# A graph layer and a routed mixture of experts: how the rows are normed, their logits made and their experts chosen

## The chip, the core and the metric

The kernel runs on one core of one Trainium2 chip. The metric is the device time of one launch in microseconds (us); less is better. "Before" is the kernel as it stands, "after" the one with the change.

## What is computed

`x` has 6250 rows (nodes) of 256 numbers. First comes a graph attention layer with four heads of 64: each row becomes its old value plus, per head, a weighted sum over its incoming edges divided by the sum of the weights. Then each row is normed (mean and variance over the 256) and goes through a layer of 8 experts, two of which are chosen by the largest of 8 logits. The part that the change touches, cut from the reference:

```python
def _layernorm(x, axis=-1, eps=1e-05):
    m = jnp.mean(x, axis=axis, keepdims=True)
    v = jnp.var(x, axis=axis, keepdims=True)
    return (x - m) / jnp.sqrt(v + eps)
...
x = x + _L0_gnn_ref(_layernorm(x, axis=-1), L0_gnn_W, L0_gnn_att, src, dst)
x = x + _L0_ffn_ref(_layernorm(x, axis=-1)[None], L0_ffn_Wr, ...)[0]
...
logits = xt @ Wr + br                       # xt: the normed row, Wr: 256 x 8
top_p, top_idx = jax.lax.top_k(jax.nn.softmax(logits, axis=-1), 2)
weights = top_p / top_p.sum(axis=-1, keepdims=True)
...                                         # xt is normed once more for the experts
```

## The kernel before, in words

The program is a chain of blocks. A block ends on all engines before the next begins: `constants`, `nodes_and_plan` (from line 103), `aggregate` (from 600), `route` (from 1071), `slot_table` (from 1360) and `experts` (from 1499). Rows are kept as 49 tiles (`NT`) of 128, one row a partition; `K["x2"]`, called `X`, holds all of them in SBUF, and `K["acc"]` the undivided sums of the four heads with the four sums of weights in the last columns (`D:ZW`).

**`route`** works on seven chunks of seven tiles (`C = 7`). VectorE takes the reciprocals of all sums of weights at once (L1177, L1179). Then, per chunk: VectorE divides, one operation a head over 7 x 64 columns (L1187); GpSimd adds the result to `X` (L1172), after which SP stores the chunk of `X` to DRAM (L1155); VectorE takes the statistics of each tile (L1192), their mean and variance (L1199), and in five operations of seven columns the inverse of the variance and that of the second norm (L1201 to L1210); ScalarE takes the two roots (L1301, L1302); VectorE norms the tiles into `xt` (L1220). The order of VectorE's work is written out: divide the next chunk, statistics of this chunk, then norm the one before.

For each normed tile TensorE turns it in two halves into PSUM (`rtps`, L1336), and ScalarE copies it from there into `xT` (L1309) and scales `xt` into `xnorm` for the experts (L1310). When four, then three tiles are turned, TensorE multiplies with the router's weights as the loaded operand (128 x 8) and the tiles as the moving one (512, then 384 columns, L1343). The logits come out as 8 rows. ScalarE copies them (L1315), TensorE turns them back, seven small transposes (L1351), and ScalarE copies the chunk's logits into `lg` (L1318). Only then does TensorE start the next chunk. SP stores the chunk's `xnorm` in one transfer (L1148); there is one `xnorm` buffer, free again when that transfer has landed.

After the seventh chunk VectorE works out the choices for all 49 tiles at once, in operations of 392 columns that each wait for the one before (the helper `after`): bias (L1244), twice the largest logit and its index (L1246 to L1254), the marks of both choices (`both`, L1256), a mask for the last tile (L1259). TensorE counts, with a triangular matrix and with ones (L1356, L1357), while ScalarE takes the exponential for the gates (L1325) and VectorE makes the gates (L1265 to L1267). VectorE then copies the counts (L1269), adds them up over the tiles in eight scans, one an expert (L1271), finds each expert's first slot (L1272 to L1277), each row's two slots (L1279 to L1286), and from the ends of the experts which expert each tile of slots belongs to (`erow`, L1289 to L1292).

**`slot_table`** turns the slots into the list of tokens of each expert tile: VectorE makes one-hot matrices (L1454 to L1457), ScalarE scales one (L1484), TensorE multiplies (L1494, L1495), VectorE reads the result (from L1459). SP meanwhile loads the experts' weights (L1407). **`experts`** gathers the rows by these tokens; each of its engines reads the expert of a tile from `erow`.

Other lines that the prediction names: L806 and L808 are VectorE operations of `aggregate`, L551 a matmul and L570 a transpose of `nodes_and_plan`.

Of the kernel before, what the change touches and what calls it, by code (L numbers as in the profile page):

```python
# [10 lines left out]
I32 = mybir.dt.int32  # L11
# [1059 lines left out]
def route(nc, K, Wr, br, xnd):  # L1071
# [3 lines left out]
    HALVES = ((0, 4), (4, C))  # L1075
    with ExitStack() as ctx:
# [14 lines left out]
        rstd = sb("rrstd", [P, NT])  # L1091
        inner = sb("inner", [P, NT])
        rin = sb("rin", [P, NT])
        xt = sb("xt", [P, C, D])
        xT = sb("rxT", [P, C, D])
        xnorm = sb("xnorm", [P, C, D])
        lg = sb("lg", [P, NT, NE])
        tmp = sb("rtmp", [P, NT, NE])
        hot = [sb(f"chosen{k}", [P, NT, NE]) for k in range(2)]
        both = sb("both", [P, NT, NE])  # L1100
        place = sb("place", [P, NT, NE])
        zero = sb("rzero", [P, NT])
        top = sb("top", [P, 2, NT])
        pick = sb("pick", [P, NT])
        p2 = sb("p2", [P, NT])
        total = sb("total", [P, NT, NE])
        upto = sb("upto", [P, NT, NE])
        ntile = sb("ntile", [P, NE])
        ntileI = sb("ntileI", [P, NE], I32)
        tend = sb("tend", [P, NE])  # L1110
        base = sb("base", [P, NE])
        tmask = sb("tmask", [1, P, NE])
        trow = sb("trow", [1, P])
        tps = [ctx.enter_context(nc.psum_tensor(f"rtps{b}", [P, 512], F32)) for b in range(2)]
        lgT = sb("lgT", [NE, C, P])
        ltps = [ctx.enter_context(nc.psum_tensor(f"ltps{b}", [P, 512], F32)) for b in range(2)]
        lps = ctx.enter_context(nc.psum_tensor("lps", [P, 512], F32))
# [3 lines left out]
        tri_done = sem("tri_done")  # L1121
        ln_step = sem("rln_step")
        root = sem("rroot")
        den = sem("den")
        divided = sem("divided")
        inverted = sem("inverted")
        lgT_ready = sem("lgT_ready")
        begun = sem("logit_turns_begun")
        lgT_out = sem("lgT_out")
        x2_ready = sem("x2_ready")  # L1130
        xt_ready = sem("xt_ready")
        turned = sem("rturned")
        xT_ready = sem("rxT_ready")
        lg_ready = sem("lg_ready")
        lg_out = sem("lg_out")
# [3 lines left out]
        xn_made = sem("xn_made")  # L1139
        rin_done = sem("rin_done")  # L1140
        xn_out = sem("xn_out")
# [3 lines left out]
        def _(sp):  # L1145
            def store_normed(c):
                sp.wait_ge(xn_made, c * C + C)
                sp.dma_start(xnd[c * C * P:(c + 1) * C * P, 0:D].rearrange("(t p) d -> p t d", p=P), xnorm[:, :, :]).then_inc(xn_out, 16)  # L1148
# [4 lines left out]
            for c in range(NT // C):  # L1153
                sp.wait_ge(x2_ready, c + 1)
# [6 lines left out]
            sp.wait_ge(xn_out, 16 * (NT // C))  # L1161

        @block.gpsimd
        def _(pool):
# [3 lines left out]

            with pool.Fori(0, NT // C) as c:
                tiles = bass.ds(c * C, C)  # L1170
                pool.wait_ge(divided, c * HEADS + HEADS)
                pool.tensor_tensor(X[:, tiles, :], X[:, tiles, :], K["acc"][:, tiles, 0:D], ALU.add).then_inc(x2_ready, 1)  # L1172

        @block.vector
        def _(dve):
# [4 lines left out]
            dve.wait_ge(den, 2)  # L1180

            def divide(c):

                tiles = slice(c * C, (c + 1) * C)
                for h in range(HEADS):
                    part = K["acc"][:, tiles, h * FH:(h + 1) * FH]
                    dve.tensor_tensor(part, part, rden[:, tiles, h:h + 1].to_broadcast([P, C, FH]), ALU.mult).then_inc(divided, 1)  # L1187

            def statistics(c):
                dve.wait_ge(x2_ready, c + 1)  # L1190
                for j in range(C):
                    dve.bn_stats(stats[:, c * C + j, :], X[:, c * C + j, :]).then_inc(ln_step, 1)  # L1192

            def moments(c):

                at = slice(c * C, (c + 1) * C)
                dve.wait_ge(ln_step, c * (2 * C + 4) + C)
                for t in range(c * C, (c + 1) * C):
                    dve.bn_aggr(mv[:, t, :], stats[:, t, :]).then_inc(ln_step, 1)  # L1199
# [12 lines left out]
            def apply(c):  # L1212
                dve.wait_ge(root, c + 1)
                for j in range(C):
                    t = c * C + j

                    if c:
                        dve.wait_ge(turned, t + 1 - C)
                        dve.wait_ge(xn_made, t + 1 - C)
# [599 lines left out]
```

## Time and profile before

| | before |
|---|---|
| median of 3 runs | 2144.62 us (2144.54 to 2147.72) |
| the profiled execution, its own time | 2143.21 us |
| its span, first to last instruction | 2141.5 us |
| TensorE busy / its weight loads | 1506.3 us / 1106.1 us |
| VectorE / ScalarE / GpSimd busy | 1338.3 / 1041.4 / 1264.7 us |
| mean granted TensorE clock, share of full speed | 0.798 |

Time lies within the span unless said otherwise, counted from its start. "Busy" is the time in which an engine executes; a share of the whole span is a mean over stages that differ. Rows of a timeline give the start, the time from there to the end of the last of the group, the engine and the line; "x7" is seven instructions merged, and the bracket is the idle time before them and what ended it. PE is TensorE's matmul, PEld its weight load, DVE VectorE, ACT ScalarE, POOL GpSimd, SP the engine that issues most transfers. An instruction's duration is longer than its distance to the next one on the same engine, since they overlap at the ends.

### The profile page before, as it was taken

What the parts mean: (1) busy time and instruction counts of PE and PEld (TensorE: products, weight loads), DVE (VectorE), ACT (ScalarE), POOL (GpSimd) and SP (SyncE); (2) the same over time, 40 slices, a digit from 0 to 9 for tenths busy, and PEclk for the clock granted to TensorE, in tenths of its full rate; (3) what the DMA queues carried; (4) which work ended last, traced back from release to release, by engine and by line L of the source; (5) the groups of instructions that cost most, each with busy time, mean ns of one, the idle gap of its engine ahead of it and who ended that gap; (6) DMA issues with size and microseconds to landing.
All of it is one profiled execution on the core that took longest, in us unless ns stands there. A gap on an engine that the chain in (4) does not pass through costs nothing. (4 is left out here: it accounts for less than half of the span.)

```text
span 2141.5 us, 38466 instructions
## 1 busy us (share of the span) xinstructions
PE 1506.3 (70%) x8404; PEld 1106.1 (52%) x8405; DVE 1338.3 (62%) x3341; ACT 1041.4 (49%) x3606; POOL 1264.7 (59%) x1206
## 2 busy tenths in 40 slices
PE   7700166666667666666666564747999999999994
PEld 6600033444344344444343342225888888888883
DVE  7421656766676676777666669764666666666662
ACT  2400067667757766768566554622333333333331
POOL 5676777777777777777777733201445544544552
PEclk9955567777776766787777777855999999999997
DMA  6411456555555655644444421546233232223235
GB/s 235 141 35 61 140 151 177 160 153 168 170 151 155 181 152 153 175 117 112 109 113 111 109 57 55 169 110 262 41 49 49 47 47 47 47 48 49 49 49 139
DMA packets 144461, 243.37 MB, mean 114 GB/s; under 512 B 34379, under 2 KB 105109, under 8 KB 141766
## 3 DMA queue, kind: packets, MB, share of 16 engines
q0 software_dynamic: 65216, 145.06, 28.9%
q1 hardware_dynamic: 79142, 97.37, 13.6%
q14 instruction: 92, 0.75, 0.1%
q8 instruction: 11, 0.18, 0.0%
HBM read 185.95 MB, written 62.78 MB: 116 GB/s over the span
## 5 line engine op out<-in xcount | busy, mean ns | idle before, releaser
L954 POOL DMA_INDIRECT z<-zt,srcV x832 | 800.9, 963 | 263.8 <-issue 185.6
L1047 PE MATMUL ups<-z,hot 128*128 128x260 f32 x1664 | 631.2, 531 | 205.7 <-ACT z L972 145.9
L972 ACT ACTIVATE z<-z 128x64 f32<-128x64 f32 x2496 | 606.6, 333 | 5.3 <-ACT z L984 4.9
L1047 PEld LDWEIGHTS ups<-z,hot 128*128 128x128 f32 x1664 | 394.5, 259 | 404.9 <-DVE acc L851 230.0
L851 DVE TENSOR_TENSOR acc<-ups,acc 128x260 f32 x832 | 349.2, 420 | 236.9 <-PE ups L1047 218.4
L1578 POOL DMA_INDIRECT x2d<-y,dest x112 | 193.3, 1726 | 298.2 <-ACT y L1678 281.1
L1613 PE MATMUL hps<-exT,w 128*128 128x256 f16 x2736 | 310.1, 274 | 6.8 <-issue 5.5
L1624 PE MATMUL yps<-w,hparts 128*128 x2688 | 302.6, 273 | 0.0
L1613 PEld LDWEIGHTS hps<-exT,w 128*128 x2736 | 267.1, 98 | 43.0 <-issue 11.0
L1624 PEld LDWEIGHTS yps<-w,hparts 128*128 128x128 f16 x2688 | 263.0, 98 | 29.8
L1666 ACT ACTIVATE h<-hps,b1T 128x256 f32<-128x256 f32 x456 | 185.0, 472 | 61.5 <-PE hps L1613 45.7
L1678 ACT ACTIVATE y<-y,slot_gate 128x256 f32<-128x256 f32 x112 | 50.8, 500 | 325.8 <-DVE y L1743 325.8
L1713 DVE CAST hparts<-h 128x1024 f16<-128x1024 f32 x114 | 82.0, 720 | 165.3 <-ACT h L1666 165.3
L1588 POOL DMA_INDIRECT xs<-xnd,token x116 | 115.3, 994 | 84.5 <-POOLq L1366 49.5
L826 DVE TENSOR_TENSOR hot<-row_ps,dstV 128x512 f32<-128x512 f32 x208 | 142.9, 687 | 15.5 <-issue 7.0
L977 ACT ACTIVATE factor<-now_max 1x256 f32<-1x256 f32 x26 | 10.8, 414 | 284.7 <-DVE now_max L816 284.7
L1715 DVE TENSOR_TENSOR hparts<-h,hparts 128x1024 f16<-128x1024 f32 x114 | 139.7, 1225 | 3.9
L1017 PE MATMUL col_ps<-ident,es_cols 128*128 128x128 f32 x26 | 11.3, 435 | 113.8 <-DVE es_cols L755 113.8
L856 DVE TENSOR_TENSOR z<-z,ex_ps 128x256 f32<-128x256 f32 x208 | 84.9, 408 | 0.0
L1743 DVE SCALAR_TENSOR_TENSOR y<-yps,b2b 128x256 f32<-128x256 f32 x112 | 42.3, 419 | 48.1 <-PE yps L1624 48.1
L1017 PEld LDWEIGHTS col_ps<-ident,es_cols 128*128 128x128 f32 x26 | 4.4, 171 | 126.1 <-DVE es_cols L755 98.4
L494 POOL DMA_INDIRECT numberI<-ids,tile_ix x49 | 48.0, 980 | 35.5 <-DVE tile_ix L304 20.8
(319 smaller groups left out, 1506.4 us busy)
## 6 DMA issues: line engine op xcount, KB each, us to landing
wraw<-in_L_ffn_W_dram SPq DMA_DIRECT2D x64, 256.0 KB, 4.2
wsplit<-wparts SPq DMA_DIRECT2D x64, 256.0 KB, 3.0
w<-wsplit SPq DMA_DIRECT2D x16, 1024.0 KB, 22.8
z<-zt,srcV POOLq DMA_INDIRECT x832
x2d<-x SPq DMA_DIRECT2D x7, 896.0 KB, 6.4
xnd<-xnorm SPq DMA_DIRECT2D x7, 896.0 KB, 4.7
out_dram<-x2d SPq DMA_DIRECT2D x5, 1250.0 KB, 13.3
x<-in_x_dram SPq DMA_DIRECT2D x6, 896.0 KB, 10.1
```

Of the source, the lines that this page charges most:

```text
L826: dve.tensor_tensor(hot[:, b, :, :], iota.unsqueeze(1).to_broadcast([P, HB, P]), K["dstV"][:, bass.ds(g * GV + HB * k, HB)].unsqueeze(2).t ...
L851: dve.tensor_tensor(rows, ups[j % NB][:, 0:ZW], rows, ALU.add).then_inc(added, 1)
L856: dve.tensor_tensor(part, part, ex.unsqueeze(2).to_broadcast([P, HEADS, FH]), ALU.mult).then_inc(v_scaled, 1)
L954: pool.indirect_dma_start(out=z[:, g % 2, j, :], out_offset=None, in_=zt[:, :], in_offset=bass.IndirectOffsetOnAxis(ap=K["srcV"][:, n:n + ...
L972: ins = act.activation(part, part, ACT.Copy, scale=z[:, h, j, D + hd:D + hd + 1])
L1047: pe.matmul(ups[j % NB][:, 0:ZW], hot[:, (j // HB) % 2, j % HB, :], z[:, h, j, :], start=True, stop=True).then_inc(multiplied, 1)
L1578: pool.indirect_dma_start(out=K["x2d"][:, :], out_offset=bass.IndirectOffsetOnAxis(ap=K["dest"][:, T * n + t:T * n + t + 1], axis=0), in_= ...
L1588: pool.indirect_dma_start(out=xs[:, n % R, t, :], out_offset=None, in_=xnd[:, :], in_offset=bass.IndirectOffsetOnAxis(ap=K["token"][:, of: ...
L1613: mm = pe.matmul(out, w1[:, bass.ds(e, 1), wp, k, m * P:(m + 1) * P].rearrange("p a h -> p (a h)"), xT[:, s % B, xp, k, :], start=(q == 0) ...
L1624: mm = pe.matmul(yps[t][:, 0:D], hp[:, hpart, s % B, m, t * P:(t + 1) * P], w2[:, bass.ds(e, 1), wp, m, :].rearrange("p a d -> p (a d)"), ...
L1666: act.activation(h[:, m, :], hps[m // 2][:, (m % 2) * EP:(m % 2 + 1) * EP], ACT.Gelu, bias=b1T[:, bass.ds(e, 1), m], scale=1.0 / SC).then_ ...
L1715: dve.tensor_tensor(hp[:, 1, s % B, ms, :], h[:, ms, :], hp[:, 0, s % B, ms, :], ALU.subtract).then_inc(h_split, 1)
```

## The change

VectorE now divides, adds and writes `X` in one operation for each tile and head, 64 columns wide, with the reciprocal as a pointer scalar; GpSimd has only the triangular matrix left. ScalarE, not VectorE, norms the rows, by a scale and a bias (`shift`, minus mean times scale) that VectorE makes once a chunk. `xt` and `xT` are rings of four tiles, `xnorm` has two buffers of a chunk. Logits are made tile by tile with the turned rows as the loaded operand and the weights as the moving one, 8 columns, straight into PSUM by rows (28 tiles in one bank, 21 in another); the copies and the turning back are gone. The choices come in two parts, the first 28 tiles and the other 21. Tables of experts and tiles lie with the expert outermost, one scan replaces eight, the total of the tiles before is added by a matmul with ones, and the gates and slots come in another order. `erow` is worked out in `slot_table`, behind its one-hot matrices.

```diff
-            with pool.Fori(0, NT // C) as c:
-                tiles = bass.ds(c * C, C)
-                pool.wait_ge(divided, c * HEADS + HEADS)
-                pool.tensor_tensor(X[:, tiles, :], X[:, tiles, :], K["acc"][:, tiles, 0:D], ALU.add).then_inc(x2_ready, 1)
...
+            def add_sums(c):
+                for t in range(c * C, (c + 1) * C):
+                    for h in range(HEADS):
+                        of = slice(h * FH, (h + 1) * FH)
+                        dve.scalar_tensor_tensor(out=X[:, t, of], in0=K["acc"][:, t, of], scalar=rden[:, t, h:h + 1], in1=X[:, t, of],
+                                                 op0=ALU.mult, op1=ALU.add).then_inc(x2_ready, 1)
...
+            def shifts(c):
+                at = slice(c * C, (c + 1) * C)
+                dve.wait_ge(root, 2 * c + 1)
+                dve.scalar_tensor_tensor(out=shift[:, at], in0=mv[:, at, 0], scalar=-1.0, in1=rstd[:, at],
+                                         op0=ALU.mult, op1=ALU.mult).then_inc(shifted, 1)
+
+            add_sums(0)
             for c in range(NT // C):
+                moments(c)
                 if c + 1 < NT // C:
+                    add_sums(c + 1)
+                shifts(c)
...
+            for part, (t0, t1) in enumerate(PARTS):
+                dve.wait_ge(lg_ready, t1)
+                after(dve.tensor_tensor(lg[:, at, :], lps[part][:, 0:(t1 - t0) * NE].rearrange("p (t e) -> p t e", e=NE),
+                                        brb[:, :].unsqueeze(1).to_broadcast(some), ALU.add))
...
+            after(dve.tensor_tensor_scan(flat[0], flat[1], flat[2], 0.0, ALU.mult, ALU.add))
+            K["upto_at"] = n.n
+            after(dve.tensor_tensor(place[:, :, :], upto[:, :, :], both[:, :, :], ALU.subtract))
+            K["before_at"] = n.n
+            after(dve.tensor_tensor(pick[:, 0, :], top[:, 1, :], top[:, 0, :], ALU.subtract))
...
+            def keep(t):
+                act.wait_ge(turned, t + 1)
+                if t >= RING:
+                    act.wait_ge(lg_ready, t - RING + 1)
+                act.activation(xT[:, t % RING, :], tps[t % 2][:, 0:D], ACT.Copy).then_inc(xT_ready, 1)
+
+            for c in range(NT // C):
+                roots(c)
+                act.wait_ge(shifted, c + 1)
+                act.wait_ge(root, 2 * c + 2)
+                if c >= 2:
+                    act.wait_ge(xn_out[c % 2], c // 2 * 16)
                 for j in range(C):
+                    t = c * C + j
+                    if t >= RING:
+                        act.wait_ge(turned, t - RING + 1)
+                    act.activation(xt[:, t % RING, :], X[:, t, :], ACT.Identity, bias=shift[:, t:t + 1], scale=rstd[:, t:t + 1]).then_inc(xt_ready, 1)
+                    if t:
+                        keep(t - 1)
+                    act.wait_ge(xt_ready, t + 1)
+                    act.activation(xnorm[:, c % 2, j, :], xt[:, t % RING, :], ACT.Copy, scale=rin[:, t:t + 1]).then_inc(xn_made, 1)
+            keep(NT - 1)
...
+            def logits(t):
+                pe.wait_ge(xT_ready, t + 1)
+                part = t >= PARTS[1][0]
+                at = t - PARTS[part][0]
+                for k in range(KD):
+                    mm = pe.matmul(lps[part][:, at * NE:(at + 1) * NE], xT[:, t % RING, k * P:(k + 1) * P], wr[:, k, :],
+                                   start=(k == 0), stop=(k == KD - 1))
                 mm.then_inc(lg_ready, 1)
+
+            for t in range(NT):
+                pe.wait_ge(xt_ready, t + 1)
+                if t >= 2:
+                    pe.wait_ge(xT_ready, t - 1)
+                for k in range(KD):
+                    mm = pe.transpose(tps[t % 2][:, k * P:(k + 1) * P], xt[:, t % RING, k * P:(k + 1) * P], K["ident"][:, :])
+                mm.then_inc(turned, 1)
+                if t:
+                    logits(t - 1)
+            logits(NT - 1)
...
+            pe.wait_ge(step, K["upto_at"])
+            pe.matmul(cps[1][:, 0:NE], K["ones"][:, :], upto[:, :, NT - 1], start=True, stop=True).then_inc(counted, 1)
+            pe.matmul(cps[0][:, 0:NT * NE], tri[:, :], flat[0], start=True, stop=False)
+            pe.wait_ge(step, K["before_at"])
+            pe.matmul(cps[0][:, 0:NT * NE], K["ones"][:, :], flat[1], start=False, stop=True).then_inc(counted, 1)
...
@@ slot_table, VectorE, behind the loop over the chunks
+            after(dve.tensor_tensor(tmask[:, :, :], K["tend"][0:1, :].unsqueeze(1).to_broadcast(tw),
+                                    K["iota"][0:1, :].unsqueeze(2).to_broadcast(tw), ALU.is_le))
+            after(dve.tensor_reduce(trow[:, :], tmask[:, :, :], AX.X, ALU.add))
+            after(dve.tensor_scalar(K["erow"][:, :], trow[:, :], float(NE - 1), None, ALU.min))
             dve.wait_ge(used, NT // C)
```

## Rows read from the trace of the kernel before

**Rows 1.** The page's first line, and the first piece of the chain that ended last.
```profile
span 2141.5 us, 38466 instructions
...
1474.12 0.76 issue
```

**Rows 2.** Stretches: us, busy us of PE, PEld, DVE, ACT, POOL; clock; DMA share, GB/s.
```profile
1380.00:1390.00 10.00, 7.84 (x29) 2.57 (x28) 2.41 (x8) 6.27 (x19) 0.00 (x0) 0.83 0.42 143
```

**Rows 3.** Timeline of `route`, with ScalarE and TensorE, late chunks above all.
```profile
1306.10 1.28 ACT L1301 ACT_TABLE_LOAD   x1 [3.99 <-PEq L612]
...
1375.38 2.35 DVE L1220 TENSOR_SCALAR xt<-x,rmv,rrstd 128x256 f32<-128x256 f32 x7 [2.59 <-ACT rrstd L1301]
...
1385.57 2.35 DVE L1220 TENSOR_SCALAR xt<-x,rmv,rrstd 128x256 f32<-128x256 f32 x7 [7.84 <-ACT rrstd L1301]
...
1390.27 0.65 PE L1336 MATMUL rtps<-ident,xt 128*128 128x128 f32 x4
...
1390.82 0.38 ACT L1309 ACTIVATE rxT<-rtps 128x256 f32<-128x256 f32 x1 [0.33 <-PE rtps L1336]
...
1391.10 0.50 ACT L1310 ACTIVATE xnorm<-xt,rin 128x256 f32<-128x256 f32 x1
...
1391.50 0.37 ACT L1309 ACTIVATE rxT<-rtps 128x256 f32<-128x256 f32 x1
...
1394.46 4.73 PE L1343 MATMUL ltps<-rxT,wr 128*8 128x512 f32 x8
```

**Rows 4.** Timeline of `route`, VectorE and GpSimd: start, us, engine, line, operation.
```profile
1307.80 8.13 DVE L1187 TENSOR_TENSOR acc<-acc,rden 128x448 f32<-128x448 f32 x8
...
1316.21 3.95 POOL L1172 TENSOR_TENSOR x<-x,acc  x1 [1.83 <-DVE acc L1187]
...
1318.88 1.31 DVE L1201 TENSOR_SCALAR rvinv<-rmv 128x7 f32<-128x7 f32 x1
...
1320.99 2.18 DVE L1187 TENSOR_TENSOR acc<-acc,rden 128x448 f32<-128x448 f32 x4
...
1328.23 2.30 DVE L1220 TENSOR_SCALAR xt<-x,rmv,rrstd 128x256 f32<-128x256 f32 x7
...
1368.71 2.38 DVE L1192 BATCH_NORM_STATS2 rstats<-x 128x6 f32<-128x256 f32 x7
...
1371.73 0.17 DVE L1201 TENSOR_SCALAR rvinv<-rmv 128x7 f32<-128x7 f32 x1
```

**Rows 5.** Timeline of the choices and of the next block's first operation.
```profile
1400.76 0.57 DVE L1244 TENSOR_TENSOR lg<-lg,brb 128x392 f32<-128x392 f32 x1 [12.79 <-issue]
...
1408.56 0.23 DVE L1259 TENSOR_SCALAR both<-both,tri 128x8 f32<-128x8 f32 x1
...
1408.94 1.64 PE L1356 MATMUL rcps<-both,tri 128*128 128x392 f32 x2 [8.52 <-DVE both L1259]
...
1412.00 0.57 DVE L1269 COPY total<-rcps 128x392 f32<-128x392 f32 x1 [1.64 <-PE rcps L1357]
...
1412.60 2.33 DVE L1271 TENSOR_TENSOR_SCAN upto<-total,rzero 128x49 f32<-128x49 f32 x8
...
1420.84 1.21 DVE L1289 TENSOR_TENSOR tmask<-tend,iota 1x1024 f32<-1x1024 f32 x1
...
1424.07 1.14 DVE L1427 CAST num<-iota 128x1792 bf16<-128x1792 f32 x1 [0.53 <-PEq L1076]
```

**Rows 6.** Timeline of the aggregation, VectorE, two issues in a row.
```profile
1273.12 0.34 DVE L806 SCALAR_TENSOR_TENSOR top_max<-gflags,into,local_max 128x128 f32<-128x128 bf16 x1
...
1273.38 0.14 DVE L808 TENSOR_TENSOR now_max<-before_max,now_max 1x4 f32<-1x4 f32 x1
```

**Rows 7.** Node stage, TensorE: L551's durations (min/median/max ns); timeline of L570.
```profile
L551 PEld LDWEIGHTS sps<-steps_up,over x98: 288/333/334, 13.1 to 33.7; 112*128 112x128 f32 x98
...
34.03 1.09 PE L570 MATMUL tps<-ident,xn 128*128 128x128 f32 x4
```

**Rows 8.** Groups of instructions of the slot table, VectorE: busy, mean ns, idle before.
```profile
L1459 DVE COPY found<-scps 128x112 f32<-128x112 f32 x1 | 0.3, 274 | 8.3 <-PE scps L1495 8.3
```

More of the change, by code:

```diff
@@ L1138, in route @@
         counted = sem("rcounted")
[L1139 to L1141 removed]
+        xn_out = [sem(f"xn_out{b}") for b in range(2)]
         block = ctx.enter_context(nc.Block())
@@ L1180, in _ @@
             dve.wait_ge(den, 2)
[L1182 to L1192, printed above, removed]
+            ln = Tally()
@@ L1212, in apply @@
[L1212 to L1219, printed above, removed]
-                    dve.tensor_scalar(xt[:, j, :], X[:, t, :], mv[:, t, 0:1], rstd[:, t:t + 1],
-                                      ALU.subtract, ALU.mult).then_inc(xt_ready, 1)
-            divide(0)
+                    dve.bn_stats(stats[:, t, :], X[:, t, :]).then_inc(ln_step, ln.one())
@@ L1239, in _ @@
             whole = [P, NT, NE]
-            number = K["iota"][:, 0:NE].unsqueeze(1).to_broadcast(whole)
-            after(dve.memset(zero[:, :], 0.0))
-            dve.wait_ge(lg_out, NT // C + 1)
+            dve.memset(zero[:, :], 0.0).then_inc(step, n.one())
+            after(dve.memset(runs[:, :, :], 1.0))
+            after(dve.memset(runs[:, :, 0:1], 0.0))
             dve.wait_ge(par_in, 32)
-            after(dve.tensor_tensor(lg[:, :, :], lg[:, :, :], brb[:, :].unsqueeze(1).to_broadcast(whole), ALU.add))
@@ new lines, in _ @@
+            after(dve.tensor_tensor(base[:, :], K["tend"][:, :], ntile[:, :], ALU.subtract))
+            after(dve.tensor_scalar(base[:, :], base[:, :], float(EP), None, ALU.mult))
+            dve.wait_ge(counted, 2)
+            after(dve.tensor_tensor(place[:, :, :], cps[0][:, 0:NT * NE].rearrange("p (e t) -> p e t", t=NT),
+                                    base[:, :].unsqueeze(2).to_broadcast([P, NE, NT]), ALU.add))
+            for k in range(2):
+                dve.tensor_tensor(hot[:, k, :, :], hot[:, k, :, :], place[:, :, :].rearrange("p e t -> p t e"), ALU.mult).then_inc(step, n.one())
@@ L1265, in _ @@
+            dve.wait_ge(p2_done, 1)
+            dve.wait_ge(step, n.n)
+            for k in range(2):
+                dve.tensor_reduce(pick[:, k, :], hot[:, k, :, :], AX.X, ALU.add).then_inc(step, n.one())
+            dve.wait_ge(step, n.n)
+            dve.tensor_copy(K["slot"][:, :, 0:NT], pick[:, :, :]).then_inc(step, n.one())
             after(dve.tensor_scalar(K["gate"][:, :, 0], p2[:, :], 1.0, None, ALU.add))
@@ L1282, in _ @@
-            after(dve.tensor_tensor(place[:, :, :], place[:, :, :], base[:, :].unsqueeze(1).to_broadcast(whole), ALU.add))
-            for k in range(2):
-                after(dve.tensor_tensor(hot[k][:, :, :], hot[k][:, :, :], place[:, :, :], ALU.mult))
-                after(dve.tensor_reduce(pick[:, :], hot[k][:, :, :], AX.X, ALU.add))
-                after(dve.tensor_copy(K["slot"][:, k, 0:NT], pick[:, :]))
-            tw = [1, P, NE]
-            after(dve.tensor_tensor(tmask[:, :, :], tend[0:1, :].unsqueeze(1).to_broadcast(tw),
-                                    K["iota"][0:1, :].unsqueeze(2).to_broadcast(tw), ALU.is_le))
@@ L1321, in _ @@
-            root_of(0)
-            for c in range(NT // C):
-                chunk(c, last=c == NT // C - 1)
+                act.activation(rstd[:, at], vinv[:, at], ACT.Sqrt).then_inc(root, 1)
+                act.activation(rin[:, at], inner[:, at], ACT.Sqrt).then_inc(root, 1)
+            def keep(t):
[3 more added lines that the diff above has]
+                act.activation(xT[:, t % RING, :], tps[t % 2][:, 0:D], ACT.Copy).then_inc(xT_ready, 1)
```

186 lines of the change are left out of this document (67 added, 119 removed).

## The prediction

> **What bounds the kernel now.** I read the chain of waits first, then the timeline from the end of the aggregation to the first expert, then what TensorE and ScalarE do in one chunk. The chain explains nothing before the first gather of the experts and is TensorE from there to the end [rows 1]. The stages are separate blocks, each beginning when every engine has left the one before, so a microsecond cut from `route` is a microsecond of the kernel, provided that the end of that block moves. The page's own shares (TensorE 70%) are an average over stages and say nothing of this one.
>
> `route` has two parts. In the first, 1307.8 to 1400.8, seven chunks go through sums, statistics, transposes and logits. In the second, 1400.8 to 1424.1, VectorE alone works out the choices. In the late chunks nothing is full: of 10 us TensorE is busy 7.84, ScalarE 6.27, VectorE 2.41 [rows 2]. VectorE waits there 7.84 us for ScalarE's root [rows 3]. The chunk is a round trip: transposes, the 512-column logit matmuls, a copy, seven turns back, a copy, each waiting for the last. Its period is 1385.57 - 1375.38 = 10.2 us [rows 3], and the first one starts only at 1328.23 [rows 4].
>
> **The change, part by part.** *Sums.* Four divisions of 448 columns (2.2 us a chunk), GpSimd's add (3.95 us, lead only) and VectorE's seven normalisations (2.3 us) go; 28 fused operations of 64 columns with a pointer scalar come [rows 4]. What one costs is not in the trace. A column is 1.04 ns: an operation of 392 takes 0.57 us [rows 5], one of 7 takes 0.17 [rows 4]. The nearest row is the same operation with a pointer at 128 columns (0.133 us of columns), whose successor starts 0.26 us after it [rows 6]; less 64 columns that is 0.19. The pointer itself costs 0.06: the eight-column operation with one takes 0.23 [rows 5], the seven-column one without takes 0.17 [rows 4]. From below: the 448-column operation is 0.52 apart, 0.467 of it columns [rows 4], so 0.06 + 0.067 = 0.13 without pointer price. From above: 0.26, the row unreduced. I take 0.19, a chunk 28 x 0.19 = 5.3 us, ends 3.6 and 7.3.
>
> The statistics of a chunk take 1368.71 to 1371.73 and then five tiny steps 0.2 apart, 4.0 us in all, where GpSimd is idle. In the early chunks the same step is 1.1 us longer: L1201 takes 1.31 against 0.17 and ends with GpSimd's add [rows 4]; that stall goes. The new shift is one tiny operation, 0.1. VectorE's period is 5.3 + 4.0 + 0.1 = 9.4.
>
> *ScalarE.* Each tile now has three operations in place of two. The copy from PSUM is followed after 0.28 by the next, the scaled one after 0.40 [rows 3]. The new normalising one has two pointers; no row has that. The step from 0.28 to 0.40 for one pointer (and SBUF) gives 0.50 for two; below, no more than the scaled one, 0.40; above, 0.65. A tile: 0.28 + 0.40 + 0.50 = 1.18; seven, 8.3.
>
> *TensorE.* A tile has two transposes and two f32 matmuls with 128 loaded columns and 8 moving ones, each in two passes. The node stage has exactly that pass: 98 from 13.1 to 33.7, 0.212 apart; four transposes right after span 1.09 us, against 0.65 in a late chunk, so that was the 1.2 GHz level [rows 7] [rows 3]. (The clock view has no record before 49.7.) With the 512-column matmuls gone (4.73 us a chunk, [rows 3]) I expect the low level through the part: the stretch of 98 such passes, packed, did not lift it. Then a tile is 2 x 0.21 + 4 x 0.212 = 1.27 us, at 2.4 GHz about half. That is over ScalarE's 1.18, and the double buffers absorb only part of it within a chunk; I take 8.7 for a chunk of the pair, between 7 x 1.18 = 8.3 and 7 x 1.27 = 8.9.
>
> *The loop they make.* ScalarE takes the roots of chunk c+1 only behind the tiles of chunk c, and VectorE's shift waits for them: that hand-over (root, shift, two semaphores) is some 0.55 from the 0.2 us rows. The period is the larger of VectorE's 9.4 and 8.7 + 0.55 = 9.25. The waits are queued in order: behind VectorE's shift wait stand the next statistics, behind ScalarE's the tiles. First shift: 1307.8 + 5.3 + 4.0 + 5.3 + 0.1 = 1322.5. Sixth: + 5 x 9.4 = 1369.5. ScalarE then does that chunk, 8.7, hands over, 0.55, does the last, 8.7, and the last copy and logits take 1.55: 1389.0. Before it was 1400.8: **11.8 us off**.
>
> *Stores.* SP issues the same 14 stores in the same order; the normed rows have two buffers now and wait for the store two chunks back. The last is issued near 1388.8 and has the 13 us of the choices to land in. Hidden; without that cover the block would end with it.
>
> *Choices.* Dependent operations of 392 columns are 0.60 apart, 0.41 of it columns, so 0.19 is fixed: 13 of them, 1400.76 to 1408.56 [rows 5]. The first 28 tiles are done while ScalarE works on the last chunk (13 x 0.43 = 5.6 of 8.7 us, hidden; 1 us is at stake if that chunk shrinks). The other 21: 13 x (0.175 + 0.19) = 4.8. Then the tail mask 0.27; one scan of 392 columns. Eight scans of 49 take 2.33, 0.29 each, where 0.19 + 0.05 would be a plain one: two cycles a column, so 0.97 for the new one. Then TensorE: before, four passes from 1408.94 released VectorE at 1412.00, 3.1; now the small matmul's two passes come first, 3.5. Under it VectorE does the subtraction and the expert bases, 2.1, so 3.5 counts. After it: base plus place 0.60, two products 1.1, two reductions 1.1, the slot copy 0.15, the three gate operations 1.0: 3.9. Sum 4.8 + 0.3 + 1.0 + 3.5 + 3.9 = 13.5 against 22.8 (1400.76 to 1423.5): **9.3 off**. In it the 2.7 us of `erow` (1420.84 to 1423.5, where the idle time before the next block's first row begins, [rows 5]) leave for the next block, where VectorE idles 8.3 us before L1459 [rows 8]; uncovered they would cost 2.7.
>
> The sum is -21.1 us against the profiled execution's 2143.21 (span 2141.5), so 2122.1; the median of runs, 2144.62, is 1.4 higher: 2123.5.
>
> **A rule against the change.** [Rows 4] show 0.06 us of fixed time per unwaited operation, and the change has 24 more of them a chunk, 1.4 us of the 5.3. The Trainium skill (VectorE: DVE Perf Modes, the section on the TRN2 errata) warns of just this: a fixed cost per instruction from SBUF, so tiles of 512 elements or more. Its formula, 58 cycles plus columns at 0.96 GHz, would make the 64-column operation 0.127 us, an estimate; that is the cheap rival below, since it has no pointer term and [rows 5] show one.
>
> **Rivals.**
> *A, cheap sums:* 0.13 each, 3.6 a chunk. The pair of ScalarE and TensorE then bounds: shift one at 1319.1, period 9.25, last shift 1374.6, end 1384.9, 25.2 us off: 2119.4. With TensorE at 2.4 GHz (chunk 8.2) 2115.6. For: the pointer's 0.06 rests on other shapes. Against: two rows agree on it.
> *B, dear sums or dear tiles:* 0.26 a sum makes the period 11.4 and the last logits late by some 2, about 2137. A tile of 1.5 us (extra waits on ScalarE, TensorE starved between groups) makes the period 10.5 + 0.55: last shift 1322.5 + 66.3 = 1388.8, end 1400.9, nothing gained but the choices: 2135.4.
> *C, TensorE's logit passes don't overlap, slower:* L1343's matmuls streamed 512 columns for each load; now each load serves 8. If a load's whole duration counts, 0.333 [rows 7], a tile is 0.42 + 1.33 = 1.76 and a chunk 12.3; the last shift 1322.5 + 6 x 12.9 = 1399.9, end 1414.1, 13.3 late less 9.3: 2148.6. It loses from 1.68 us a tile, a pass of 0.31. Against: the 98 passes of [rows 7] were 0.212 apart with the same durations.
> *D, the activation table:* if the biased operation and the root needed different tables, each chunk would pay two loads of 1.28 [rows 3]: period 8.7 + 0.55 + 2.6 = 11.8, end 1404.9, 2139.4. The trace has one load for roots and copies together. The Trainium skill (ScalarE: Activation LUTs, the section on table sets) says that identity is in every set, which no run here shows yet.
>
> **How the numbers follow.** Forecast 0.55 (2119 to 2129), A 0.17, B 0.20, C 0.04, D 0.02, something unseen 0.02. A measurement of this kernel tells about 0.2%, 4.3 us, from no change: faster means under 2140.3. A, B and the forecast are, D nearly so: 0.93, within 0.03, slower 0.04. The range reaches from A at the high clock, 2116, to near B's end, 2135.
>
> **What would show it.** L1187, L1172 and L1343 gone; 196 sums 0.19 apart; the first root some 9.5 us after the reciprocals; shifts 9.4 apart with VectorE never idle between; one table load before the last; logit passes 0.21 apart; the last logits near 1389; no VectorE work but 13 short steps, the scan and one stall near 1.5 us behind them; the next block from about 1403; `erow` inside it with VectorE's wait there down to 5.6. A VectorE that waits for roots in every chunk would prove the pair, not the sums, to be the bound; a next block later than 1424 would prove the forecast wrong.

## The result, and the profile after

The kernel after takes **2124.14 us** (median of 4 runs, 2122.88 to 2124.81); the kernel before took 2144.58 us on the same chip (4 runs, 2142.70 to 2147.72). The ratio is 0.9906, 95% interval 0.9893 to 0.9918: faster by 20.4 us, where 2123.5 us was forecast. The profiled execution has a span of 2121.2 us, 20.3 less than before.

The change lives in `route`. I measure it as one stretch, from VectorE's reciprocals of the sums of weights to the first operation of `slot_table`, and call that *the stage*: 1306.39 to 1424.07 us before, 117.7 us, and 1307.23 to 1404.84 after, 97.6 us. So 20.1 us of the 20.3 come from there. What stands ahead of it moves by a few us between executions (1306.4 to 1310.2 in those below) and has nothing to do with it, which is why the experiments are read by the stage as well as by the time.

First the timeline of `route` after, VectorE, two chunks and the hand-over to the last (start, us to the end of the last of the group):

```profile
1308.64 5.57 DVE L1178 SCALAR_TENSOR_TENSOR x<-acc,rden,x 128x64 f32<-128x64 f32 x28
...
1318.24 5.52 DVE L1178 SCALAR_TENSOR_TENSOR x<-acc,rden,x 128x64 f32<-128x64 f32 x28
...
1371.44 0.16 DVE L1203 SCALAR_TENSOR_TENSOR rshift<-rmv,rrstd 128x7 f32<-128x7 f32 x1
1371.55 2.38 DVE L1189 BATCH_NORM_STATS2 rstats<-x 128x6 f32<-128x256 f32 x7
1373.97 0.58 DVE L1192 BATCH_NORM_AGGREGATE rmv<-rstats 128x2 f32<-128x6 f32 x7
1374.58 0.17 DVE L1194 TENSOR_SCALAR rvinv<-rmv 128x7 f32<-128x7 f32 x1
...
1375.44 0.20 DVE L1198 RECIPROCAL inner<-inner 128x7 f32<-128x7 f32 x1
1379.98 0.17 DVE L1203 SCALAR_TENSOR_TENSOR rshift<-rmv,rrstd 128x7 f32<-128x7 f32 x1 [4.34 <-ACT rrstd L1288]
```

The 28 sums of a chunk take 5.5 us, the statistics 4.1 with none of the 1.1 us stall of [rows 4]. The shifts stand at 1323.68, 1333.23, 1342.79, 1352.33, 1361.88 and 1371.44: 9.55 apart, and none has idle time before it. Only the seventh waits for ScalarE's root, 8.54 after the sixth: that is the one place where ScalarE sets the pace. The clock and the busy time by stretches (us, busy of PE, PEld, DVE, ACT, POOL, granted clock, DMA share, GB/s), one of a middle chunk and one that answers to [rows 2]:

```profile
1340.00:1350.00 10.00, 8.83 (x46) 8.74 (x47) 9.79 (x52) 8.86 (x26) 0.00 (x0) 0.50 0.55 184
1380.00:1390.00 10.00, 9.84 (x51) 9.72 (x49) 5.84 (x17) 9.63 (x24) 0.00 (x0) 0.50 0.35 116
```

In the middle VectorE is full (9.79 of 10) while ScalarE has 8.86; in the last chunk it is the other way round. TensorE has the lower of its two clock levels throughout (granted clock 0.50). One tile in the timeline of ScalarE and of TensorE's weight loads:

```profile
1345.79 0.37 ACT L1295 ACTIVATE rxT<-rtps 128x256 f32<-128x256 f32 x1
...
1345.94 0.32 PEld L1334 LDWEIGHTS rtps<-ident,xt 128*128 128x128 f32 x2
...
1346.06 0.50 ACT L1311 ACTIVATE xnorm<-xt,rin 128x256 f32<-128x256 f32 x1
...
1346.24 0.98 PEld L1325 LDWEIGHTS lps<-wr,rxT 128*128 128x128 f32 x4
...
1346.46 0.60 ACT L1307 ACTIVATE xt<-x,rshift,rrstd 128x256 f32<-128x256 f32 x1
...
1346.95 0.37 ACT L1295 ACTIVATE rxT<-rtps 128x256 f32<-128x256 f32 x1
```

From copy to copy is 1346.95 - 1345.79 = 1.16 us; the new operation with two pointers takes 0.49 of it (1346.46 to 1346.95), the copy 0.27, the scaled one 0.40. TensorE's tile, 0.30 of transposes (1345.94 to 1346.24) and 0.86 of logits, is as long. The choices behind the last logits, which answer to [rows 5]:

```profile
1390.18 0.33 DVE L1229 TENSOR_TENSOR lg<-lps,brb 128x168 f32<-128x168 f32 x1 [3.79 <-PE lps L1325]
...
1394.57 0.44 DVE L1242 TENSOR_TENSOR both<-chosen 128x168 f32<-128x168 f32 x1
1395.05 0.23 DVE L1245 TENSOR_SCALAR both<-both,tri 128x8 f32<-128x8 f32 x1
1395.32 0.97 DVE L1250 TENSOR_TENSOR_SCAN upto<-runs,both 128x392 f32<-128x392 f32 x1
...
1399.92 0.57 DVE L1266 TENSOR_TENSOR place<-rcps,base 128x392 f32<-128x392 f32 x1 [1.56 <-PE rcps L1346]
1400.53 1.56 DVE L1269 TENSOR_TENSOR chosen<-chosen,place 128x392 f32<-128x392 f32 x2
1402.19 1.03 DVE L1274 TENSOR_REDUCE pick<-chosen 128x49 f32<-128x392 f32 x2
...
1404.84 1.15 DVE L1418 CAST num<-iota 128x1792 bf16<-128x1792 f32 x1 [0.53 <-PEq L1078]
```

The first part's 13 operations lie at 1380.75 to 1386.4, inside the last chunk. Behind the last logits 1404.84 - 1390.18 = 14.7 us are left of 23.3 (1400.76 to 1424.07 in [rows 5]). And `erow` stands in `slot_table` now, before the wait that was 8.3 us [rows 8]:

```profile
1443.08 1.21 DVE L1451 TENSOR_TENSOR tmask<-tend,iota 1x1024 f32<-1x1024 f32 x1
...
1451.55 0.28 DVE L1456 COPY found<-scps 128x112 f32<-128x112 f32 x1 [5.78 <-PE scps L1492]
```

### The profile page after: what moved, and what is told of

Same layout as the page of the kernel before. It is cut to its first block and busy times, and to the rows that moved or that the text cites. A ratio compares the mean times of both kernels' runs of the same rounds, so it can differ in the third digit from the quotient of the medians.

```text
span 2121.2 us, 38691 instructions
## 1 busy us (share of the span) xinstructions
PE 1502.1 (71%) x8497; PEld 1144.0 (54%) x8498; DVE 1336.3 (63%) x3472; ACT 1058.0 (50%) x3634; POOL 1235.7 (58%) x1199
## 6 DMA issues: line engine op xcount, KB each, us to landing
out_dram<-x2d SPq DMA_DIRECT2D x5, 1250.0 KB, 13.5
```

## The experiments

The theory on record: VectorE's sums and statistics (9.4 us a chunk, measured 9.55) set the period, and the pair of ScalarE and TensorE with its hand-over lies just under. The rival: the pair sets it, and shorter sums bring nothing. Each kernel below is the kernel after with the one edit named, unless it says before; 7, 10 and 11 have several, and 10 and 11 build on 1. The diffs are cut to the lines that matter.

**1. Wide sums.** Five operations a chunk (four divisions of 448 columns, one add of 1792) in place of 28:

```diff
-                for t in range(c * C, (c + 1) * C):
-                    for h in range(HEADS):
-                        ...
+                for h in range(HEADS):
+                    part = K["acc"][:, tiles, h * FH:(h + 1) * FH]
+                    dve.tensor_tensor(part, part, rden[:, tiles, h:h + 1].to_broadcast([P, C, FH]), ALU.mult)
+                dve.tensor_tensor(X[:, tiles, :], X[:, tiles, :], K["acc"][:, tiles, 0:D], ALU.add)
```

> The kernel after, with the sums in wide operations on VectorE: four divisions of 448 columns and one addition of 1792 columns a chunk, in place of 28 fused operations of 64. Theory S (VectorE's sums set the pace of the chunks until ScalarE's 8.55 us a chunk takes over): the sums of a chunk fall from 5.44 us to about 4.15, the first shift comes 2.6 us sooner, the period falls from 9.55 to 8.55, so the stage ends about 7.6 us sooner than after: some 2116.5 us. Rival P (the pair of ScalarE and TensorE sets the pace already and the sums are hidden): only the lead is won, 2.6 us: 2121.5.

Measured: 2116.43 us (ratio to before 0.9873, 0.9857 to 0.9889); stage 89.9. VectorE's timeline:

```profile
1341.85 2.18 DVE L1179 TENSOR_TENSOR acc<-acc,rden 128x448 f32<-128x448 f32 x4
1344.07 2.02 DVE L1181 TENSOR_TENSOR x<-x,acc 128x1792 f32<-128x1792 f32 x1
1346.33 0.17 DVE L1205 SCALAR_TENSOR_TENSOR rshift<-rmv,rrstd 128x7 f32<-128x7 f32 x1 [0.24 <-ACT rrstd L1290]
...
1354.88 0.17 DVE L1205 SCALAR_TENSOR_TENSOR rshift<-rmv,rrstd 128x7 f32<-128x7 f32 x1 [0.23 <-ACT rrstd L1290]
```

The sums fall from 5.4 to 4.2 us, the period to 8.55, and from the third on each shift waits for a root. So the sums did set the period, and the pair's own is 8.55 us, not 9.25. **The fused, narrow sums that the change brought in are dearer than the plain wide ones on the same engine** (7.7 us of the stage); experiment 2 says by what. Beside before this did not show, since the period there was the round trip's 10.2.

**2. No pointer.** The same 28 operations with a constant; this leaves the division out.

```diff
-                        dve.scalar_tensor_tensor(..., scalar=rden[:, t, h:h + 1], ...)
+                        dve.scalar_tensor_tensor(..., scalar=1.0, ...)
```

> The kernel after, with the constant 1.0 in place of the pointer scalar in the fused sums; this leaves out the division by the sum of the weights. If the pointer has a price of its own, the operations lie 0.13 us apart and not 0.194, the sums of a chunk take 3.7 us, and under theory S the first shift comes 3.5 us sooner, the period falls to ScalarE's 8.55 and the whole ends 8.5 us sooner than after, near 2115.6. Under rival P it ends 3.5 us sooner. If the pointer is free, the operations stay at 0.19 and nothing moves.

Measured: 2113.23 us (one run), stage 89.1, 8.5 less than after, as expected. With the division left out the rows differ, and perhaps the choices behind them, so only the stage is compared.

```profile
1349.22 3.83 DVE L1178 SCALAR_TENSOR_TENSOR x<-acc,x 128x64 f32<-128x64 f32 x28
1353.70 0.17 DVE L1203 SCALAR_TENSOR_TENSOR rshift<-rmv,rrstd 128x7 f32<-128x7 f32 x1 [0.64 <-ACT rrstd L1288]
```

Less the fixed end of an operation, 28 take (3.83 - 0.1) / 28 = 0.133 us each; with the pointer it is (5.52 - 0.1) / 28 = 0.194. The pointer costs 0.06 us, as [rows 5] and [rows 4] had given, and the period is the pair's 8.54 again. Width alone is not what made the narrow sums dear: without the pointer the 28 take 3.7 us a chunk, less than the 4.2 of the five wide ones, which pass over the columns twice (3584 in all against 1792). The pointer's 28 x 0.06 = 1.7 us turns that round.

**3. The norms back on VectorE.**

```diff
-            def shifts(c):
-                ...
+            def apply(c):
+                ...
+                    dve.tensor_scalar(xt[:, j, :], X[:, t, :], mv[:, t, 0:1], rstd[:, t:t + 1], ALU.subtract, ALU.mult)
```

> The kernel after, with VectorE norming the rows again (seven operations of 256 columns a chunk, behind the sums of the next chunk) and ScalarE only copying and scaling. Theory S: VectorE's period is 5.44 + 4.0 + 2.35 = 11.8 us against 9.55, and the last logits come about 11 us later than after: some 2135 us. Rival P: ScalarE has 0.5 us a tile less to do, TensorE's 1.17 us a tile stays, so the time is the same or up to 1 us less than after.

Measured: 2136.47 us (one run), stage 107.6, 10.0 more. The norms of successive chunks:

```profile
1337.49 2.35 DVE L1207 TENSOR_SCALAR xt<-x,rmv,rrstd 128x256 f32<-128x256 f32 x7
1349.19 2.35 DVE L1207 TENSOR_SCALAR xt<-x,rmv,rrstd 128x256 f32<-128x256 f32 x7
```

The period is 11.7 us, VectorE's 5.4 + 4.1 + 2.3. Experiments 1 and 2 take 1.2 and 1.7 us from VectorE's chunk and leave the pair's alone, this one adds 2.2: the period follows VectorE's work up, and down until it meets 8.55. The rival is refuted.

**4. Before, with only its logits by tokens.** The old sums, norms and choices; transposes and logits tile by tile as in the change.

```diff
-                        mm = pe.matmul(ltps[...], wr[:, k, :], xT[...], ...)
+                mm = pe.matmul(lps[:, t * NE:(t + 1) * NE], xT[:, t % C, k * P:(k + 1) * P], wr[:, k, :], ...)
```

> The kernel before, with only the logits changed: made tile by tile between the transposes, with the turned rows loaded, and read by VectorE from PSUM at the end; sums, GpSimd's addition, VectorE's norms and the choices stay. If the round trip through 512-column matmuls, copies and turns back was what bounded the late chunks, the period falls from 10.2 to about 9.1 and the last logits follow the last transposes after 1.5 us and not 6: some 11 us off, near 2133.5. If the period was set by something else (the root's wait, VectorE), only the tail of 4 to 5 us goes: 2140. If the passes with 8 moving columns cost their whole load time, 0.33 each, it gets slower, by some 10 us.

Measured: 2152.93 us (ratio 1.0048, 1.0031 to 1.0064), **slower than before, a clear miss**; stage 128.6 against 117.7. ScalarE's timeline:

```profile
1366.99 0.38 ACT L1310 ACTIVATE rxT<-rtps 128x256 f32<-128x256 f32 x1 [4.65 <-DMA xnd<-xnorm]
...
1372.53 0.38 ACT L1310 ACTIVATE rxT<-rtps 128x256 f32<-128x256 f32 x1 [0.40 <-PE rtps L1335]
...
1373.70 0.38 ACT L1310 ACTIVATE rxT<-rtps 128x256 f32<-128x256 f32 x1 [0.40 <-PE rtps L1335]
...
1379.37 0.38 ACT L1310 ACTIVATE rxT<-rtps 128x256 f32<-128x256 f32 x1 [4.69 <-DMA xnd<-xnorm]
```

The work of a chunk is done in 7.7 us (1366.99 to 1374.68), and then ScalarE waits 4.7 us until the one `xnorm` buffer has been stored. In the kernel before the round trip of the logits had covered that transfer: it starts at the first of these rows, transfers of this kind land there after 4.7 us (median of seven), and the first copy of the next chunk, 5.4 us later, waits for TensorE and not for it.

```profile
1375.27 0.36 SPq L1148 DMA_DIRECT2D xnd<-xnorm  x1
...
1380.64 0.38 ACT L1309 ACTIVATE rxT<-rtps 128x256 f32<-128x256 f32 x1 [0.34 <-PE rtps L1336]
```

My expectation had no term for the buffer that this store frees.

**5. The same with two `xnorm` buffers.**

```diff
-        xnorm = sb("xnorm", [P, C, D])
+        xnorm = sb("xnorm", [P, 2, C, D])
```

> The kernel before with its logits by tokens and also a second xnorm buffer; sums, norms and choices as before. Theory: the order by tokens lost its gain to the store's wait alone (4.65 us in each chunk), so without it the period falls from 12.4 to about 9 us (7.4 us from the first copy of a chunk to its last scaling, 0.2 us of roots, 0.4 us to the first row, 0.9 us of transposes); the earlier expectation of 2133.5 us comes back, 2132 to 2137 us. Rival: the order by tokens is itself no gain with VectorE making the rows, or GpSimd's adds and VectorE's statistics (4.2 us a chunk) take the store's place as the bound; then 2143 us or more.

Measured: 2137.21 us (ratio 0.9964, 0.9950 to 0.9978), stage 111.5: 17.2 us less than with one buffer; the second buffer and the waits that follow from it are the only difference. The new period is 9.57 us, not 9:

```profile
1354.51 0.58 DVE L1200 BATCH_NORM_AGGREGATE rmv<-rstats 128x2 f32<-128x6 f32 x7
1355.12 1.34 DVE L1202 TENSOR_SCALAR rvinv<-rmv 128x7 f32<-128x7 f32 x1
...
1357.26 2.35 DVE L1221 TENSOR_SCALAR xt<-x,rmv,rrstd 128x256 f32<-128x256 f32 x7
1359.52 2.23 DVE L1188 TENSOR_TENSOR acc<-acc,rden 128x448 f32<-128x448 f32 x4
```

VectorE does not wait for a root in these chunks: 2.1 us of divisions, 4.1 of statistics, 2.3 of norms, and 1.1 of stall in a tiny operation (L1202) that ends with GpSimd's add. The last two norms, 9.15 apart, do wait for a root; beside their statistics GpSimd no longer adds. So the store had taken the gain, and behind it comes what the rival had named second (GpSimd's adds and VectorE's statistics), at a lower price: the time stayed at the upper end of the 2132 to 2137 us.

The kernel before has the same rate on VectorE: the norms of its first five chunks start at 1328.23, 1337.75, 1347.31, 1356.87 and 1366.45, 9.56 apart, without a wait, and only the last two wait for the round trip, which turns at 10.2 from the start (ScalarE's copies of finished logits run from 1339.18 to 1400.46). The change swapped VectorE's work, with its stall, for other work of the same length.

**6. The kernel after with one buffer.**

```diff
-                if c >= 2:
-                    act.wait_ge(xn_out[c % 2], c // 2 * 16)
+                if c >= 1:
+                    act.wait_ge(xn_out[(c - 1) % 2], (c + 1) // 2 * 16)
```

> The kernel after, with one xnorm buffer instead of two, so that the scaling of a chunk waits for the store of the chunk before it. Theory (seen in the kernel before with only its logits by tokens, where the first copy of each chunk waited 4.65 and 4.91 us for that store): now that no logits' round trip stands between chunks, nothing covers the store, each of the six later chunks is some 3 to 3.7 us longer (a period of 12.4 to 13 us in place of 9.55, since 8.1 us of ScalarE's tiles follow 4.7 us of wait), and the time is 2124.1 + 18 to 21 = 2142 to 2145 us. Rival: the wait of 9.55 - 8.3 = 1.2 us that ScalarE has anyway, and the ring of ahead-made rows, hide the store; then 2124 to 2127 us.

Measured: 2152.05 us (ratio 1.0030, 1.0020 to 1.0040), stage 123.6, 26 more than after. The whole gain of the change, and more, hangs on that buffer.

```profile
1354.56 0.60 ACT L1307 ACTIVATE xt<-x,rshift,rrstd 128x256 f32<-128x256 f32 x1 [5.47 <-DMA xnd<-xnorm]
1368.48 0.60 ACT L1307 ACTIVATE xt<-x,rshift,rrstd 128x256 f32<-128x256 f32 x1 [5.51 <-DMA xnd<-xnorm]
```

The period is 13.9 us. The mechanism was right, the size (18 to 21 us) too small: a wait is 5.5 us and not 4.7, 8.3 us of ScalarE's work follow it, so each of the six later chunks grows by 4.3. Up to the last shift the waits add 21.2 us, behind it 4.8.

**7. GpSimd adds again,** with the divisions wide on VectorE and the order two chunks ahead.

```diff
+            with pool.Fori(0, NT // C) as c:
+                tiles = bass.ds(c * C, C)
+                pool.wait_ge(divided, c * HEADS + HEADS)
+                pool.tensor_tensor(X[:, tiles, :], X[:, tiles, :], K["acc"][:, tiles, 0:D], ALU.add)
```

> The kernel after, with its 28 sums of a chunk as four wide divisions on VectorE (2.2 us) and one add on GpSimd (3.95 us in the kernel before), issued two chunks ahead. Theory that VectorE's sums and statistics set the period of 9.55 us: VectorE has 2.2 + 4.2 = 6.4 us a chunk, ScalarE's 8.3 + 0.25 us becomes the bound, the period is 8.5 us, and the time is 2124.1 + 3 to 4 us of a later first chunk (the second chunk's divisions 2.2 us and a statistic held by GpSimd's add 1.3 us) - 5 x 1.0 = about 2122 to 2123; against the wide sums wholly on VectorE (2116.4 us) it is the later start that costs. Rival: GpSimd's adds hold VectorE's statistics in every chunk (1.31 us each in the kernel before); as that fits in the 2.1 us that VectorE would have free, it would not show, but at twice that the period stays at 9.5 us and the time is 2127 us or more.

Measured: 2130.03 us (ratio 0.9930, 0.9913 to 0.9946), stage 101.2: a miss, 3.6 us worse than after with 3 us a chunk less on VectorE. VectorE's and GpSimd's timelines:

```profile
1342.40 3.97 POOL L1168 TENSOR_TENSOR x<-x,acc  x1 [6.39 <-DVE acc L1184]
```

```profile
1344.41 1.98 DVE L1208 SCALAR_TENSOR_TENSOR rshift<-rmv,rrstd 128x7 f32<-128x7 f32 x1 [2.29 <-ACT rrstd L1294]
...
1354.78 1.97 DVE L1208 SCALAR_TENSOR_TENSOR rshift<-rmv,rrstd 128x7 f32<-128x7 f32 x1 [2.30 <-ACT rrstd L1294]
```

The shift, 0.17 us elsewhere, takes 1.98 and ends at 1346.39, with GpSimd's add (1346.37). It is on the hand-over, so the period is 8.5 + 1.8 = 10.36. I had looked for the stall in the statistics, where it would have been hidden; the rival's number, 2127 us or more, came true in another way than it said.

**8. One part of choices.**

```diff
-    PARTS = ((0, 28), (28, NT))
+    PARTS = ((0, NT),)
```

> The kernel after, with the choices in one part of 49 tiles behind the last logits. Theory: two parts are worth what the narrower operations save behind the last logits, 12 x (0.60 - 0.365) + 0.4 for the strided write = +3.2 us, since the first part's 5.6 us lie in VectorE's wait for the last chunk; the stage (from VectorE's reciprocals to the next block's first operation) goes from 97.6 to 100.8 us, the time to about 2127.3 us. Rival: the first part was not hidden and took its time from the norms or from TensorE's last logits; then the stage grows by less than 1 us.

Measured: 2127.25 us (ratio 0.9920, 0.9905 to 0.9935), stage 100.8: +3.2 us, as expected.

**9. `erow` back in `route`,** behind the gates; the same three operations are gone from `slot_table`.

```diff
             after(dve.tensor_tensor(K["gate"][:, :, 1], p2[:, :], K["gate"][:, :, 0], ALU.mult))
+            after(dve.tensor_tensor(tmask[:, :, :], K["tend"][0:1, :]..., K["iota"][0:1, :]..., ALU.is_le))
+            after(dve.tensor_reduce(trow[:, :], tmask[:, :, :], AX.X, ALU.add))
+            after(dve.tensor_scalar(K["erow"][:, :], trow[:, :], float(NE - 1), None, ALU.min))
```

> The kernel after, with the three erow operations back at the end of the choices. Theory: in routing they lie on the chain, +2.7 us in the stage (97.6 to 100.3), while at their new place they were behind a wait of VectorE for TensorE's compare products (5.78 us after, 8.3 before), so nothing comes back behind it: +2.7 us in all, 2126.8 us. Rival: the three operations delay the inverse's compares at their new place in part, or GpSimd, which uses what they make, waits longer; then less than 2 us separates the two.

Measured: 2125.88 us (ratio 0.9912, 0.9897 to 0.9928), stage 100.3, +2.7. VectorE's wait in `slot_table` is 8.3 us again in the groups of instructions, and from that block's first operation to this row are 46.65 us (1407.02 to 1453.67) against 46.71 after:

```profile
L1456 DVE COPY found<-scps 128x112 f32<-128x112 f32 x1 | 0.3, 274 | 8.3 <-PE scps L1492 8.3
```

The runs put the difference at 1.7 us, within their own scatter (2124.11 to 2127.51), so by the time alone the rival, less than 2 us, is not excluded; the stage and the idle time show that nothing of the 2.7 is paid back behind it, in that block.

**10. Wide sums with early roots and places kept by tiles.**

```diff
+                    if j == C - 3 and c + 1 < NT // C:
+                        roots(c + 1)
```

> The kernel after with wide sums (four divisions and one add on VectorE a chunk), ScalarE's two roots of the next chunk issued after the fifth of the seven tiles of this one, and the places kept tile by tile so that no read of them is strided. Theory: with wide sums ScalarE bounds, period 8.55 us of which 7 x 1.16 = 8.1 are tiles, and the hand-over of 0.4 us (the roots, VectorE's 0.17 us shift, the semaphores) is hidden if the roots come early: six hand-overs, about -2 us with some of it lost to waits for TensorE's transposes, and the two strided products at 0.83 us fall to 0.57 us, -0.5 us: 2116.4 - 2 to 2.5 = 2114 to 2114.5 us. Rival: TensorE's tile of 1.175 us at 1.2 GHz is as long as ScalarE's and the period stays at 8.3 to 8.5 us: 2115.5 to 2116 us.

Measured: 2117.52 us (ratio 0.9868, 0.9852 to 0.9885), stage 88.0, 1.9 less than in experiment 1. The stage fell by about what was expected (2 to 2.5 us): 0.5 of it in the choices, and 1.4 in the loop, where VectorE's own chunk of 8.28 us took over as the bound. The time, 2114 to 2114.5 expected, did not fall below experiment 1's, whose own kernel before was 1.8 us lower; against their befores the two are 27.6 and 26.9 us. The base plus place, which reads PSUM across the table, and the products of the slots:

```profile
1393.10 0.57 DVE L1268 TENSOR_TENSOR rtmp<-rcps,base 128x392 f32<-128x392 f32 x1 [1.57 <-PE rcps L1350]
1393.70 1.04 DVE L1271 TENSOR_TENSOR chosen<-chosen,rtmp 128x392 f32<-128x392 f32 x2
```

**11. And each shift ahead of half of the next divisions,** with the roots after the sixth tile instead of the fifth. VectorE's period was 8.28, and the lead of a whole chunk's sums before the first shift stayed to the end.

```diff
                 moments(c)
+                divide(c + 1, range(2))
                 shifts(c)
+                divide(c + 1, range(2, HEADS))
+                add_up(c + 1)
```

> The wide sums with early roots, and now each chunk's shift is issued after two of the next chunk's four divisions instead of after all its sums, the roots after tile 6 of 7. In the wide sums with early roots the period was 8.28 us, VectorE's 4.2 + 4.1, with ScalarE's 8.1 beside it; the first shift waited for the whole of the second chunk's sums, and this lead of 4.2 us stays to the end because both engines have the same period. Theory: the two divisions (1.1 us) cover the roots, so the lead shrinks by 3.1 us, the period grows by 0 to 0.2 us: the stage goes from 88.0 to 85 to 86.5 us, and against the kernel before the gain grows from 27.6 to about 30 us: 2114.5 to 2115.5 us beside a before of 2145.1. Rival: with its lead gone ScalarE meets VectorE's statistics in each chunk and the period goes to 8.8 us or more: then the stage is 88 us or longer.

Measured: **2110.80 us** (5 runs, 2110.43 to 2112.38; ratio 0.9845, 0.9831 to 0.9858), stage 85.4. Shifts come from 1317.96 to 1359.68, 8.34 apart, the first 9.3 us after the first division where experiment 1 has 12.5. It beats both kernels: 33.6 us under its before, where after has 20.4. The stage is as expected; the time is some 4 us below what I had written, which I had counted from experiment 10 with its longer remainder (2.3 us more ahead of the stage and 3.4 more behind it than after).

All kernels side by side (the stage and the period are read from VectorE's timeline):

| kernel | time, us | stage, us | period, us |
|---|---|---|---|
| before | 2144.6 | 117.7 | 10.2 |
| after | 2124.1 | 97.6 | 9.55 |
| 1 wide sums | 2116.4 | 89.9 | 8.55 |
| 2 no pointer (no division) | 2113.2 | 89.1 | 8.54 |
| 3 norms on VectorE | 2136.5 | 107.6 | 11.7 |
| 4, 5 before by tokens, one and two buffers | 2152.9, 2137.2 | 128.6, 111.5 | 12.4, 9.57 |
| 6 one buffer | 2152.1 | 123.6 | 13.9 |
| 7 GpSimd adds | 2130.0 | 101.2 | 10.36 |
| 8 one part / 9 `erow` back | 2127.3 / 2125.9 | 100.8 / 100.3 | |
| 10 early roots / 11 early shifts | 2117.5 / 2110.8 | 88.0 / 85.4 | 8.28 / 8.34 |

## Why the prediction was right

*Sums.* 0.19 us each was taken between 0.13 and 0.26; 0.194 was measured, and experiment 2 shows both of its parts, 0.133 and 0.06. Rival A had cheap sums of 0.13 with the pair as the bound. Experiment 2 shows that bound once the pointer is gone, at a period of 8.54 and not of its 9.25. The estimate from the Trainium skill (VectorE: DVE Perf Modes, the section on the TRN2 errata), 0.127 us, agrees with the 0.133 measured without a pointer, and is a third too low for the operation that the kernel uses. The fixed cost per instruction that it warns of is there, 0.133 - 0.067 = 0.07 us, but by itself it does not make the narrow sums the dearer ones here (3.7 us a chunk in experiment 2, 4.2 in experiment 1); the pointer does.

*Statistics and period.* 4.0 against 4.1, no stall; 9.4 against 9.55.

*ScalarE.* 0.28 + 0.40 + 0.50 = 1.18 against 0.27 + 0.40 + 0.49 = 1.16 a tile. One table load at 1306.80 serves the whole loop and the next is that of the exponential at 1389.00, so rival D is out. The Trainium skill (ScalarE: Activation LUTs, the section on table sets) says that copy and identity are in every set. The trace agrees: one load of 1.28 us serves the roots and all copies and identities of the loop.

*TensorE.* Granted clock 0.50, logit passes 0.214 apart: as forecast, and rival C, 0.31 and more a pass, is out. The term that was too large is the transposes': 0.30 us for the two, not 0.42. This is TensorE's own pace and not ScalarE's: in experiment 4, where ScalarE waits 0.40 us for it at each tile, the tiles are 1373.70 - 1372.53 = 1.17 us apart. With it the chunk of the pair is 8.1 us in place of 8.7, and the hand-over 0.43 in place of 0.55. Since VectorE set the period, this shows only in the last hand-over, 8.54 against 9.25.

*The loop.* The stage began 0.8 us later than in the trace of before. The sixth shift came at 1371.44 against 1369.5: that 0.8, 0.3 in the first chunks, 0.8 from five periods. The last hand-over gave 0.7 back, and VectorE had the last logits at 1390.18 against 1389.0. From the first sum it is 81.5 us (1308.64 to 1390.18), before 93.0: 11.4 off, 11.8 forecast. Of these 5.4 are the earlier start (the first shift comes 15.0 us behind the first sum, the first norm before came 20.4 behind the first division), 5.0 are six periods (56.3 us against the round trip's 61.3), and 1.0 lies behind the last. One step was right by luck: from the last shift to the last logits 8.7 + 1.55 was forecast and 10.2 measured, but the chunk took 8.3 (1379.98 to 1388.3) and the end 1.9.

*Choices.* 14.1 us (1390.18 to the end of the gates at 1404.3) against 13.5: the step that was mis-sized is "two products 1.1". They take 1.56, and `both` 0.44 instead of 0.33, since the tables lie with the expert outermost and these operations cross them with a stride; experiment 10, with the product's operand by tiles, has 1.04. I had given all operations of one width one price. The wide scan, two cycles a column, was right: 0.97. Up to the next block 8.65 us are off, 9.3 forecast.

*The sum.* 11.4 + 8.65 = 20.1 in the stage, and 0.2 in the rest; 21.1 had been forecast. That the median lies only 0.6 us from 2123.5 is closer than the sum deserves: its terms were off by 1.0 together, and the four runs are 1.9 us apart.

*Stores.* "Hidden" was right, but the sentence that named the two buffers gave them no price. Experiments 4 to 6 do: 17 to 26 us. A reader of the diff could pass over that line; it is worth as much as all the rest.

## What to carry to other kernels

When a change removes a slow step from a loop, list what that step was covering, buffers that a transfer must free above all: here the logits' round trip hid a 5 us store, and shortening the loop without a second buffer made the kernel slower than before. Price a fused operation by its whole chunk, not by the operations that it merges: 28 narrow ones with pointers took 5.4 us where 5 wide ones took 4.2, and without pointers 3.7. And where two engines share a loop at nearly one period, what one does before its first hand-over stays on the path to the end; moving that hand-over forward, behind just enough other work to cover it, gained another 2.6 us at nearly the same period (8.28 and 8.34).

## What the runs showed of the hardware that was not expected

- A strided f32 operand in SBUF on VectorE: the product of 392 columns takes 0.83 us when one operand is read across the table (1.56 for two, overlapping), 0.57 when it is read straight (before, L1284); written across, 224 columns take 0.54 against 0.39 and 392 take 0.82 (experiment 8). Read across from PSUM, 392 columns cost nothing extra: 0.57 (L1268, experiment 10).
- A pointer scalar costs VectorE 0.06 us per operation, nearly half of what the 64-column operation costs without.
- While GpSimd adds, some of VectorE's operations stand still until the add ends; seen of divisions, the tiny L1201 and the shift. The 7-column shift takes 1.98 us and ends with the add (experiment 7), the eight divisions of [rows 4], with GpSimd's first add among them, take 8.13 us where four later ones take 2.18, and the surplus, 8.13 - 4.4 = 3.7, is about the 4.04 us of that add. The statistics do not feel it: beside an add, too, the seven take 2.38 and the seven aggregations 0.58, as after (experiment 5). Why these two kinds differ was not tried.
- Two f32 transposes at the lower clock level, back to back with logit passes, take 0.30 us of TensorE and not twice 0.21.
